# Three buffers for the halves of f, and a turn that begins behind a landed store

## The edit

`fp` has three buffers, chosen like those of `ft` (even turns, odd turns, and the last group of an image). Neither ScalarE nor GpSimd waits for the transpose any longer before it writes `fp`. The semaphore of the transposes becomes three, one for each buffer. In SyncE's queue the wait for the store of group g - 2 stood ahead of the load; it now stands at the beginning of turn g, ahead of the transpose. To make room, `wconv_raw` now lies in the third `ft` buffer and `wsq` in `wn`; both are used only in the setup.

```diff
-        fp = sb("fp", [P, 2, TILES * 2 * TILE], F16)
+        fp = sb("fp", [P, 3, 2, TILES * 2 * TILE], F16)
...
-        wconv_raw = sb("wconv_raw", [P, C])
+        wconv_raw = ft[:, 2, :, :].rearrange("p a m -> p (a m)")[:, 0:2 * C].bitcast(F32)
...
-        wsq = sb("wsq", [P, C])
+        wsq = wn[:, :, :].rearrange("p t o -> p (t o)")
...
-        t_done = sem("t_done")
+        t_done = [sem(f"t_done{k}") for k in range(3)]
...
+        def turned(n, j):
+            return 16 * (n + 1) if j == GROUPS - 1 else 16 * (GROUPS // 2 * n + j // 2 + 1)
...
                 sp.dma_start_transpose(ft[:, sl, :, :].rearrange("p a (q c) -> p (a q) c", c=CM),
-                                       fp[:, :, :].rearrange("p a m -> p (a m)")).then_inc(t_done, 16)
+                                       fp[:, sl, :, :].rearrange("p a m -> p (a m)")).then_inc(t_done[sl], 16)
...
             def load_ahead(n, j):
                 k = group_no(n, j)
                 m = k + AHEAD
-                if not isinstance(k, int) or k > 0:
-                    sp.wait_ge(y_stored[j - 1], stores_of(n if j > 0 else n - 1))
-                    sp.sem_inc(sp_paced, 1)
...
             def step(n, j, plain):
                 g = group_no(n, j)
+                if plain or g > 1:
+                    sp.wait_ge(y_stored[j - 2], stores_of(n if j > 1 else n - 1))
+                    sp.sem_inc(sp_paced, 1)
                 if plain or g + CONV_LEAD < CHUNKS:
                     transpose(g + CONV_LEAD, j + CONV_LEAD)
...
-            def rest_of_f(g):
+            def rest_of_f(g, j):
+                s = small_slot(j)
                 pool.wait_ge(fh_ready, g + 1)
-                if not isinstance(g, int) or g > 0:
-                    pool.wait_ge(t_done, 16 * g)
-                pool.tensor_tensor(fp[:, 1, :], f_all, fp[:, 0, :], ALU.subtract).then_inc(fl_ready, 1)
+                pool.tensor_tensor(fp[:, s, 1, :], f_all, fp[:, s, 0, :], ALU.subtract).then_inc(fl_ready, 1)
...
-            def round_f(g):
+            def round_f(g, j):
                 act.wait_ge(gf_ready, g + 1)
-                if not isinstance(g, int) or g > 0:
-                    act.wait_ge(t_done, 16 * g)
-                nc.scalar.activation(fp[:, 0, :], f_all, ACT.Copy).then_inc(fh_ready, 1)
+                nc.scalar.activation(fp[:, small_slot(j), 0, :], f_all, ACT.Copy).then_inc(fh_ready, 1)
...
-                pe.wait_ge(t_done, 16 * (g + 1))
+                pe.wait_ge(t_done[small_slot(j)], turned(n, j))
```

More of the change, by code:

```diff
@@ L272, in _ @@
             load(0, 0, first_loaded[0])
-            sp.dma_start(wconv_raw[:, :], w_conv).then_inc(params_loaded, 16)
+            sp.dma_start(wconv_raw, w_conv).then_inc(params_loaded, 16)
             sp.dma_start(wfuse_raw[:, :, :], w_fuse.rearrange("(h p) c -> p h c", p=P)).then_inc(params_loaded, 16)
@@ L415, in image @@
                     if not final or j + CONV_LEAD < GROUPS:
-                        rest_of_f(group_no(n, j + CONV_LEAD))
+                        rest_of_f(group_no(n, j + CONV_LEAD), j + CONV_LEAD)
             split_x(0, 0, 0)
@@ L452, in _ @@
             rest_of_weights(0)
-            rest_of_f(0)
+            rest_of_f(0, 0)
             split_x(2, 2, 2 * CHUNK)
-            rest_of_f(1)
+            rest_of_f(1, 1)
             with pool.Fori(0, N - 1) as n:
@@ L537, in step @@
                         round_weights(n + 1)
-                    round_f(lead)
+                    round_f(lead, j + CONV_LEAD)
             def image(n, final):
@@ L556, in _ @@
             make_gf(0)
-            round_f(0)
+            round_f(0, 0)
             act.wait_ge(first_loaded[2], 16)
@@ L561, in _ @@
             make_gf(1)
-            round_f(1)
+            round_f(1, 1)
             with act.Fori(0, N - 1) as n:
@@ L607, in _ @@
             link(nc.vector.tensor_copy(tap_half[TILE:P, :], tap_coef[TILE:P, 1, :]))
-            link(nc.vector.tensor_tensor(wsq[:, :], wconv_raw[:, :], wconv_raw[:, :], ALU.mult))
-            nc.vector.tensor_reduce(wnorm2[:, :], wsq[:, :].rearrange("p (g e) -> p g e", e=CPG),
+            link(nc.vector.tensor_tensor(wsq, wconv_raw, wconv_raw, ALU.mult))
+            nc.vector.tensor_reduce(wnorm2[:, :], wsq.rearrange("p (g e) -> p g e", e=CPG),
                                     AX.X, ALU.add).then_inc(wnorm2_ready, 1)
```

## The program it belongs to

```python
xn = _gn(x)                                   # 32 groups of 16 channels, per image
f = relu(einsum('nchw,oc->nohw', xn, W_conv) + b_conv)       # 512 -> 128 channels
g = relu(xn.mean((2, 3)) @ W_conv.T + b_conv)                # one number per image and channel
kern1 = ((g * wk + bk) * wck + bck)           # 5x5 taps per image and channel
kern2 = ((g * wk2 + bk2) * wck2 + bck2)       # 3x3 taps, used with dilation 2
o1 = depthwise(f, kern1, dil=1, pad=2)
o2 = depthwise(f, kern2, dil=2, pad=2)
y1 = einsum('nchw,oc->nohw', o1, W_fuse) + b_fuse            # 128 -> 256 channels
y2 = einsum('nchw,oc->nohw', o2, W_fuse) + b_fuse
return x + concatenate([y1, y2], axis=1)
```

## Baseline

| what | before |
|---|---|
| time, median of 3 runs | 1777.41 us (1776.87 to 1777.66) |
| profiled execution: its time, its span | 1781.02 us, 1779.2 us |
| TensorE matmul busy | 1700.1 us, 96% |
| GpSimd busy | 1428.8 us, 80% |
| VectorE busy | 1363.2 us, 77% |
| ScalarE busy | 1264.4 us, 71% |
| packets of the DMA queue of all transfers, share of 16 engines | 98.7% |
| issue to landing, median: load, store, transpose | 6.4, 5.0, 4.1 us |
| one rounding of f on ScalarE, one subtraction on GpSimd | 948 ns, 1900 ns |
| mean granted TensorE clock | 0.997 |

### One profiled run, no edit

The page is one execution under the profiler, slowest core; times in us unless marked ns, Lnnn a source line. Parts: engine busy times, 40 slices in busy tenths (PEclk is TensorE's granted clock), DMA queues, the critical chain, the costliest instruction groups (busy, mean ns, idle before and its releaser), DMA issues.

```text
span 1779.2 us, 56627 instructions
## 1 busy us (share of the span) xinstructions
PE 1700.1 (96%) x19630; PEld 1560.9 (88%) x19630; DVE 1363.2 (77%) x2392; ACT 1264.4 (71%) x2179; POOL 1428.8 (80%) x1325
## 2 busy tenths in 40 slices
PE   1899999999999999999999999999999999999997
PEld 1789999999999989999989999999998889999986
DVE  7678787778787777787787787787787777787754
ACT  1677777777777777777777777777777777777774
POOL 5778888888888888888888887888887888888883
PEclk9999999999999999999999999999999999999999
DMA  7599999999999999999999999999999999999966
GB/s 277 119 283 301 294 300 312 301 294 297 296 301 314 295 299 296 298 299 316 295 300 295 296 296 316 296 298 294 298 298 310 288 299 297 298 308 302 296 197 198
DMA packets 646003, 514.49 MB, mean 289 GB/s; under 512 B 416224, under 2 KB 645856, under 8 KB 645984
## 3 DMA queue, kind: packets, MB, share of 16 engines
q1 hardware_dynamic: 645984, 514.25, 98.7%
HBM read 205.92 MB, written 205.52 MB: 231 GB/s over the span
## 4 chain that ended last, share of the span: by engine, by line
DMA 40%; POOL 21%; ACT 10%; issue 9%; DVE 9%; SPq 5%; PE 4%; POOLq 1%; DVEq 1%; ACTq 0%
DMA ft<-fp 28%; POOL fp L381 16%; DMA x_ring<-in_x_dram 11%; ACT fp L507 7%; POOL x_lo L374 4%; DVE stats L591 4%; DVE x_ring L719 3%; ACT x_hi L486 3%; SPq L296 2%; SPq L304 2%; DVE chan L660 1%; PE y_banks L782 1%; PE f_bank L782 1%; PE y_banks L783 0%; PE y_banks L784 0%
## 5 line engine op out<-in xcount | busy, mean ns | idle before, releaser
L374 POOL TENSOR_TENSOR x_lo<-x_ring,x_hi 128x448 fp32r<-128x448 f32 x896 | 928.9, 1069 | 102.5 <-ACT x_hi L486 101.5
L591 DVE BATCH_NORM_STATS2 stats<-x_ring 128x6 f32 (+1 forms) x896 | 509.8, 615 | 285.6 <-DMA x_ring<-in_x_dram 284.5
L381 POOL TENSOR_TENSOR fp<-f_pair,fp 128x896 f16<-128x896 f32 x224 | 425.6, 1900 | 173.3 <-ACT fp L507 173.2
L719 DVE SCALAR_TENSOR_TENSOR x_ring<-y_banks,bfuse,x_ring 128x896 f32 (+3 forms) x512 | 513.2, 1018 | 52.4 <-PE y_banks L784 51.4
L486 ACT ACTIVATE x_hi<-x_ring 128x448 fp32r (+1 forms) x896 | 444.5, 568 | 0.0
L837 PE MATMUL even_bank<-band_hi,ft 128*128 128x96 f16 (+3 forms) x3136 | 389.5, 202 | 6.7 <-DMA ft<-fp 6.7
L838 PE MATMUL even_bank<-band_lo,ft 128*128 128x96 f16 (+3 forms) x3136 | 388.6, 202 | 0.0
L839 PE MATMUL even_bank<-band_hi,ft 128*128 128x96 f16 (+3 forms) x3136 | 387.5, 201 | 0.0
L507 ACT ACTIVATE fp<-f_pair 128x896 f16<-128x896 f32 x224 | 212.5, 948 | 210.4 <-DMA ft<-fp 210.4
L782 PE MATMUL f_bank<-x_hi,wn_hi 128*128 128x448 f32 (+1 forms) x896 | 349.7, 390 | 5.7 <-POOL wn_lo L400 4.4
L837 PEld LDWEIGHTS even_bank<-band_hi,ft 128*128 128x128 f16 x3136 | 298.6, 98 | 54.0 <-issue 46.6
(11 more groups left out here) (107 smaller groups left out, 2535.5 us busy)
## 6 DMA issues: line engine op xcount, KB each, us to landing
x_ring<-in_x_dram SPq DMA_DIRECT2D x224, 896.0 KB, 6.4
out_dram<-x_ring SPq DMA_DIRECT2D x224, 896.0 KB, 5.0
ft<-fp SPq DMA_TRANSPOSE x224, 4.1
wconv_raw<-in_L_conv_W_conv_dram SPq DMA_DIRECT2D x1, 256.0 KB
wfuse_raw<-in_L_conv_W_fuse_dram SPq DMA_DIRECT2D x1, 128.0 KB
bfuse<-in_L_conv_b_fuse_dram SPq DMA_DIRECT2D x2, 0.5 KB
taps_row<-in_L_conv_wck_dram SPq DMA_DIRECT2D x2, 0.0 KB
taps_row<-in_L_conv_bck_dram SPq DMA_DIRECT2D x2, 0.0 KB
```

What stands on the lines that cost most here:

```text
L374: pool.tensor_tensor(x_lo[:, s, t, 0:CHUNK], x_ring[:, t, bass.ds(at, CHUNK)], x_hi[:, s, t, 0:CHUNK].bitcast(F32), ALU.subtract).then_inc ...
L381: pool.tensor_tensor(fp[:, 1, :], f_all, fp[:, 0, :], ALU.subtract).then_inc(fl_ready, 1)
L591: ins = nc.vector.bn_stats(stats[:, t, bass.ds(BN * k, BN)], x_ring[:, t, bass.ds(at, CHUNK)])
L719: ins = nc.vector.scalar_tensor_tensor(xs, y_halves[:, h, :, lo:hi], bfuse[:, h:h + 1], xs, ALU.add, ALU.add)
```

## Measured

The edit cost 0.63% of the run time.

The changed kernel took 1788.15 us (median of 4 runs, 1787.82 to 1789.52) against 1777.14 us of the kernel before (4 runs, 1776.63 to 1777.66): ratio 1.0063, 95% interval 1.0046 to 1.0081. It is slower by 11 us. The profiled execution's span is 1787.7 us against 1779.2.

What follows compares the result with a forecast made beforehand. TensorE was taken to bound the steady part; about 0.1 us less per turn, over four turns, would cut each of 31 stalls by 0.3 to 0.4 us, 9 to 12 us in all, less some overlap: 1769 us, between 1755 and 1782.

Steps and rivals of the forecast that it cites:

- TensorE sets the pace, and only its 23.2 us of waits for the channel averages can move: TensorE, steady part: busy for 96% of the span; 23.2 us of waits over 31 images, 0.75 us each, could be won.
- The 210.4 us of ScalarE's waits behind the transpose are off TensorE's path: ScalarE: its 210.4 us of waiting on the transpose do not lie on the path of TensorE, which bounds the kernel.
- the old ring: One buffer of halves before the change: transpose landing 4.1 us, rounding 0.95, subtraction 1.90, issue about 0.4, together 7.3.
- The wait for the store will set the turn: SyncE's queue: three buffers cut the one-buffer ring, and the moved wait for the store then paces each turn.
- The turn will be 7.2 us: SyncE's turn after the change: store issued 2.10 us behind the transpose, landing 5.0, handing over about 0.1, together 7.2.
- the sign: Whole kernel: faster expected; chances 0.57 faster by over 0.2%, 0.24 within 0.2%, 0.19 slower by over 0.2%.
- a gain of 0.1 us: Each turn of SyncE's queue: about 0.1 us shorter, from a period of 7.3 us to 7.2.
- Four turns lie between the weight norm and the load that matters: From weight norm to the load closing the next image's statistics: four turns, so this load comes about 0.4 us sooner.
- The other side would need the store's landing to grow to 5.3 us, for 1796 us: Store landing at 5.3 us: turn 7.5, four turns lose 0.6, time near 1796 us; slower by over 0.2%: chance 0.19.
- Some of the gain goes because load and transpose overlap more: Full DMA engines: more overlap of load and transpose takes an unsized part of the 9 to 12 us gain.

## Afterwards

### Why the prediction was wrong

The main cause: the moved wait makes a ring of each turn of SyncE's queue (store lands, small instructions, transpose issued, next store issued, lands), and this ring is 7.41 us long where the old turn was 7.31. Four such turns lie in each image between the weight norm and the load that closes the next image's statistics, so this load comes about 0.4 us later. TensorE's waits for the channel averages, which need these statistics, grow from 23.2 to 33.1 us without the first. The profiled span grew by 8.5 us: 9.9 there, less about 1.2 in TensorE's other waits and its busy time. With the moved wait alone, and the one old buffer, the kernel took 1790.8 us: the loss is the wait's. With both parts and only the wait for the store put behind SyncE's two other waits, so that 0.21 us leave the ring, the turn was 7.24 us and the kernel took 1768.5 us. With three more semaphore increments in the ring the turn was 7.57 us and the kernel took 1805.5 us. Five kernels with the transposes kept clear of the stores lie near one line: mean turns of 7.24, 7.31, 7.41, 7.43 and 7.57 us gave 1768.5, 1777.1, 1788.2, 1790.8 and 1805.5 us, about 110 us for each us of turn.

Point by point:

- "TensorE sets the pace, and only its 23.2 us of waits for the channel averages can move": right for this change, too narrow as a rule. TensorE is busy for 95% of the span, but the chain that ended last runs through its work for 4% before and 5% after; it runs from the load through the statistics and the weight norm through four turns to the next such load, and TensorE waits by what this loop is longer than its own work. With three more increments only 5.1 of 16 us came in that wait, and in the slowest kernel, at 1840.7 us with the store ahead of the transpose, the wait was gone.
- "The 210.4 us of ScalarE's waits behind the transpose are off TensorE's path": half right. They went to nothing without a gain, and ScalarE waits that much longer elsewhere. But they belonged to the old ring that the same prediction wrote down: the transpose's landing is 28% of the chain that ended last before, and the rounding that waits for it 7%.
- "The wait for the store will set the turn": right. SyncE waits for a store in 222 of 224 turns, and in all but 40 nothing later holds the transpose.
- "The turn will be 7.2 us": this step failed, and with it the sign. It was summed as 2.10 us from transpose to store, 5.0 for the landing and 0.1 of handing over. Measured were 1.98 on average (a transpose of 1.42 us and 0.56 behind it), 5.1, and 0.31: together 7.4. The 0.31 us are the mis-sized term; the 2.10 was that of the slower of two kinds of turn, 0.12 above the mean, and hid a part of the miss. Behind the moved wait SyncE still goes through an increment, the computing of a wait value, two further waits, though both had been met before, and their increments. The old turn was put right, 7.3 against 7.31, so a gain of 0.1 us became a loss of 0.1. A difference between two rings of nearly equal length needs each small instruction counted, and the chain of the kernel before had most of them, 0.21 us from SyncE's first wait (L292) to the transpose (872 to 890 us, start and length in us):

```profile
878.84 0.02 SPq L292
...
879.05 1.55 SPq L296
```

- "Four turns lie between the weight norm and the load that matters": right. The chain shows four, and 0.10 us in each of them in 31 images are 12 us; the kernel lost 11.
- "The other side would need the store's landing to grow to 5.3 us, for 1796 us": right in kind, wrong in its condition. The landing grew only to 5.1; the uncounted instructions did the rest. Its sum was off too: turns of 7.5 us against 7.3 are 0.8 us over four, not 0.6, and 1802 us.
- "Some of the gain goes because load and transpose overlap more": too small a price for the open ring. What the buffers do alone was not asked, and is worse. With three buffers and the old place of the wait the kernel took 1797.9 us, as transposes then start close behind a store; 96 of 206 took over 2 us to issue, where the kernel before had 3 of 209. A part of that loss is TensorE's granted clock: it fell from 2.4 to 1.2 GHz five times, right behind waits of 1.9 to 2.6 us for the channel averages, for some 17 us together, or about 8.5 of the 19 us by which the profiled span grew (an estimate). The single buffer had kept transposes at least 5.0 us behind the store in all but 4 turns, without being meant to.

The Trainium skill, page "DMA: Bandwidth & Descriptors", section "Issuing engines are not separate DMA queues", says that the sequencer's time to initiate a DMA is usually small relative to the DMA itself. Here it isn't: 1.42 us of a transpose that lands in 4.0, and it stands in the ring whole.

### What to carry to other kernels

When a buffer is added and a wait takes its place as the brake, write down the new ring with every instruction between the wait's release and the transfer, and put the wait that is met last directly ahead of what it guards; here that order was worth 20 us of 1788. Before removing a wait on a transfer queue, look at what it keeps apart: one that costs nothing by itself may be what keeps two transfers from running into each other. The share of busy time of a full-looking transfer queue (98.7% here, before and after) does not say whether the turn can be shorter. And an engine that is busy for 96% of the span can still follow a loop that hardly touches it: read the chain that ended last as well.

### What the runs showed of the hardware

- A DMA transpose that is issued close behind a store is slow already in its issue: 1.42 us on average in the changed kernel, where the store has landed, 2.64 on average when issued 3 to 4.4 us behind it, a median of 3.57 when issued 0.65 us behind it, with landings of 4.0, 4.7 (median of the run in which they were mixed) and 5.9 us. The end of a load in flight does not do it: in the changed kernel each transpose starts about 4.4 us behind a load that takes 6.5 us to land, and takes 1.3 or 1.5. A transpose close behind a load, with no store in flight, was not tried, so that the store itself and the amount of work in the queue are not told apart.
- The Trainium skill, in the same section of the page "DMA: Bandwidth & Descriptors", has DMAs run on the same 16 DMA engines and interleave there, whichever engine started them. A transpose that lands in 5.9 us behind a store, instead of 4.0, agrees with that.
- An instruction of SyncE that only counts, or waits for something already met, costs 0.05 to 0.1 us with the gap behind it; three increments together made a turn 0.16 us longer.
- TensorE's granted clock fell from 2.4 to 1.2 GHz behind five of the eight waits of 1.7 to 2.6 us for the channel averages in the kernel with three buffers alone. In the kernel before and the changed one, where the longest such wait is 1.4 and 1.5 us, it stayed at 2.4 from 100 to 1700 us.
- Shifting the starts of the transfers in a queue whose engines show 98.7% of their time as taken still moved the turn from 7.24 to 7.57 us; the share stayed between 98.3% and 98.8% in the five kernels whose transposes are kept clear of the stores.
